# The low part of the key features made by Pool instead of DVE, in a random-feature attention stage

### What is the reference?

```python
def _kernel_feature_map(x, proj):
    z = jnp.einsum('bhtd,hdf->bhtf', x, proj)
    return jnp.exp(z - jnp.max(z, axis=-1, keepdims=True))
...
q_prime = _kernel_feature_map(q, proj)
k_prime = _kernel_feature_map(k, proj)
kv = jnp.einsum('bhtf,bhtd->bhfd', k_prime, v)
k_sum = jnp.sum(k_prime, axis=2)
z = 1.0 / (jnp.einsum('bhtf,bhf->bht', q_prime, k_sum) + 1e-06)
out = jnp.einsum('bhtf,bhfd,bht->bhtd', q_prime, kv, z)
```

### What does the change do?

Pool makes the low part of each key tile right behind the high part, and DVE's list loses its ten subtractions per pair. The two starting counts of `k_ready` move with them. The order of everything else stays.

```diff
-            def keys_hi(hp, t):
+            def split_k(hp, t):
                 pool.wait_ge(feat_ready, hp * (2 * NT) + (t + 3))
                 pool.wait_ge(kv_added, hp * NT + (t + 1))
                 nc.gpsimd.tensor_copy(k_hi[0:M, t % 2, :], feat[0:M, t % 2, :]).then_inc(k_hi_ready, 1)
-
+                pool.wait_ge(k_hi_ready, hp * NT + (t + 1))
+                nc.gpsimd.tensor_tensor(k_lo[0:M, t % 2, :], feat[0:M, t % 2, :], k_hi[0:M, t % 2, :].bitcast(F32),
+                                        ALU.subtract).then_inc(k_ready, 1)
+
+            pool.sem_inc(k_ready, 2)
...
                 for s in range(STEPS):
-                    keys_hi(hp, 2 * s)
-                    keys_hi(hp, 2 * s + 1)
+                    split_k(hp, 2 * s)
+                    split_k(hp, 2 * s + 1)
                     if hp and s < 3:
                         split_att(hp - 1, 2 + s)
...
-            def split_k(hp, t):
-                dve.wait_ge(k_hi_ready, hp * NT + (t + 1))
-                nc.vector.tensor_tensor(k_lo[0:M, t % 2, :], feat[0:M, t % 2, :], k_hi[0:M, t % 2, :].bitcast(F32),
-                                        ALU.subtract).then_inc(k_ready, 1)
-
...
                     maximum(hp, 2 * s + 1, 2 * s + 1)
-                    split_k(hp, 2 * s)
-                    split_k(hp, 2 * s + 1)
                     if hp and s < 3:
                         invert(hp - 1, 2 + s)
...
-            dve.sem_inc(k_ready, 2)
```

### Where does the old version spend its time?

How to read it: one execution, slowest core, us unless ns; L and a number is a source line. 1 busy time by engine, 2 the same in 40 slices (tenths; PEclk the granted TensorE clock), 3 DMA queues, 4 the chain that set the end, 5 groups by cost and what they waited for, 6 DMA issues and landing times. The chain is left out here.

```text
span 1596.7 us, 25363 instructions
## 1 busy us (share of the span) xinstructions
PE 1444.0 (90%) x9720; PEld 1347.9 (84%) x9720; DVE 797.5 (50%) x1517; ACT 549.3 (34%) x1241; POOL 260.2 (16%) x301
## 2 busy tenths in 40 slices
PE   5899899999998899999999999499999999589766
PEld 4688899999997798988988988399999999467543
DVE  7667333031412477777777777520202010289866
ACT  2358512121311364564664655420202010200143
POOL 0011000000000234334334323200000000144203
PEclk9999999999999899999999999799999999799979
DMA  8231443231413502202202203690101000888454
GB/s 224 35 90 33 147 124 102 69 104 60 136 42 104 138 8 75 62 27 76 62 27 76 63 14 124 232 200 27 59 26 59 26 7 26 259 229 209 132 129 130
DMA packets 142255, 150.51 MB, mean 94 GB/s; under 512 B 42645, under 2 KB 125605, under 8 KB 141779
## 3 DMA queue, kind: packets, MB, share of 16 engines
q1 hardware_dynamic: 140400, 144.11, 31.8%
q0 software_dynamic: 1760, 5.12, 1.2%
HBM read 99.89 MB, written 49.31 MB: 93 GB/s over the span
## 5 line engine op out<-in xcount | busy, mean ns | idle before, releaser
L1209 ACT ACTIVATE att_feat<-att_ps_z,att_neg_max 125x256 f32<-125x256 f32 x320 | 130.6, 479 | 186.7 <-DVE att_neg_max L1313 171.9
L1313 DVE TENSOR_REDUCE att_neg_max<-att_ps_z 125x2 f32<-125x512 f32 x160 | 103.3, 679 | 12.3 <-PE att_ps_z L1429 10.8
L132 PE MATMUL sage_ps_p<-sage_wn_hi,turned_hi 128*125 128x256 f32 x320 | 90.6, 283 | 17.6 <-DVE sage_wn_lo L1620 17.6
L1636 DVE TENSOR_TENSOR sage_mid<-sage_ps_s,sage_mean 125x256 f32<-125x256 f32 x40 | 17.0, 425 | 176.4 <-ACT sage_mean L1608 174.9
L1669 PE MATMUL sage_ps_a<-sage_p_hi,sage_adj 125*125 125x256 f32 x400 | 96.4, 281 | 0.0
L1671 PE MATMUL sage_ps_a<-sage_p_lo,sage_adj 125*125 125x256 f32 x400 | 96.3, 281 | 0.0
L132 PE MATMUL sage_ps_p<-graph_wide_hi,turned_hi 128*125 128x256 f32 x320 | 90.8, 284 | 4.7 <-PEq L92 2.8
L1318 DVE TENSOR_TENSOR att_k_lo<-att_feat,att_k_hi 125x512 fp32r<-125x512 f32 x80 | 64.9, 825 | 57.0 <-POOL att_k_hi L1164 57.0
L133 PE MATMUL sage_ps_p<-graph_wide_lo,turned_hi 128*125 128x256 f32 x320 | 90.4, 282 | 0.0
L133 PE MATMUL sage_ps_p<-sage_wn_lo,turned_hi 128*125 128x256 f32 x320 | 90.4, 282 | 0.0
L134 PE MATMUL sage_ps_p<-graph_wide_hi,turned_lo 128*125 128x256 f32 x320 | 90.2, 282 | 0.0
(11 more groups left out here) (273 smaller groups left out, 4444.5 us busy)
## 6 DMA issues: line engine op xcount, KB each, us to landing
sage_raw_f<-in_L_ffn_w SPq DMA_DIRECT2D x16, 512.0 KB, 4.0
adj_dram<-graph_adj SPq DMA_DIRECT2D x1, 5468.8 KB
sage_adj<-adj_dram SPq DMA_DIRECT2D x5, 1093.8 KB
att_raw_v<-v SPq DMA_DIRECT2D x8, 625.0 KB
oT_hi<-att_att_hi SPq DMA_DIRECT2D x40, 125.0 KB, 1.8
oT_lo<-att_att_lo SPq DMA_DIRECT2D x40, 125.0 KB, 1.9
turned_hi<-hT_hi SPq DMA_DIRECT2D x8, 625.0 KB
turned_lo<-hT_lo SPq DMA_DIRECT2D x8, 625.0 KB
```

Of the source, the lines that this page charges most:

```text
L132: pe.matmul(out, lh, rh, start=first, stop=False)
L1209: last = nc.scalar.activation(feat[0:M, t % 2, h * NF:(h + 1) * NF], ps_z[t % 2][0:M, h * NF:(h + 1) * NF], ACT.Exp, bias=neg_max[0:M, t % ...
L1313: nc.vector.tensor_reduce(neg_max[0:M, t % 2, :], ps_z[t % 2][0:M, :].rearrange("p (h f) -> p h f", h=2), AX_X, ALU.max, negate=True).then ...
```

### What were the times without the change?

| | before |
|---|---|
| time, median of 3 runs | 1602.73 us (1600.1 to 1603.12) |
| the profiled execution: its own time | 1598.6 us |
| its span in the profile | 1596.7 us |
| granted TensorE clock, mean of the span | 0.966 |
| TensorE (PE) busy | 1444.0 us, 90% |
| DVE busy | 797.5 us, 50% |
| ScalarE (ACT) busy | 549.3 us, 34% |
| Pool busy | 260.2 us, 16% |

### What happened to the run time?

Faster: a run takes 0.87% less time than it did.

| | before | after |
|---|---|---|
| time, median | 1602.14 us (1600.1 to 1603.12) | 1587.7 us (1585.47 to 1591.02) |
| ratio to before, 95% interval | 1 | 0.9913 [0.9892, 0.9934] |
| span of the profiled execution | 1596.7 us | 1583.6 us |
| DVE busy | 797.5 us | 737.3 us |
| Pool busy | 260.2 us | 357.0 us |

The kernel became 14.4 us (0.9%) faster; both medians are of four runs. The last line is read from the copy of the key-value product that ScalarE makes once in each pair: its first and its seventh start lie at 572.75 and 935.23 us before, at 571.99 and 920.67 us after, six periods apart.

What follows compares the result with a forecast made beforehand. TensorE was taken to set the pace in attention, busy 55.57 of 58 us per pair. Of 18.1 us of its waits (11.3 + 6.8), about 11 us would come back, giving 1592 us, between 1583 and 1603.

Steps and rivals of the forecast that it cites:

- the last two key tiles of a pair: Key half of attention: these tiles are also finished earlier; TensorE's 6.8 us wait for the keys' low part counted as recoverable.
- Pool just keeps up: Pool in attention: 4.0 us a step, 5.9 us in three steps splitting an output, against TensorE's 5.8 us.
- The price of Pool's subtraction: Pool's key tiles: 1.268 us per 125x512 subtraction against DVE's 0.825; with the cast, 2.0 us a tile.
- The mis-sized term: TensorE's waits in attention: a little over half of 18.1 us (11.3 + 6.8) comes back, about 11 us.
- the mechanism on DVE's side: DVE's order loses 64.9 us of subtractions and 57.0 us of standing; maxima can come about 2 us earlier per two-tile step.
- the passing on to the next stage's loads: After attention: the next stage's loads start from TensorE's last query product, so they move with it.
- a bound: Attention: taking work off DVE saves at most TensorE's idle time, about 2.4 us per pair, some 19 us over eight.
- a pair as 58 us and a step as 5.8 us: Attention: one head pair lasts 58 us, so one TensorE step is 58/10 = 5.8 us.
- The way to a slower kernel: Attention: Pool and DVE slow each other, feature buffers free late; 19 us lost, 1622 us; slower by over 0.2%: 0.11.

### Why was the prediction right, and what in it was too small?

**The main cause.** In the kernel before, DVE's list from the maxima of one key step to those of the next held two maxima, a stand in front of Pool's cast, two subtractions, a reciprocal and a split: 7.31 us in one such step, where the same step takes 6.30 us with nobody making the low part, and TensorE's average step there 5.58 us. The maxima came late, so ScalarE's features came late, so TensorE stood. The change took the stand and the subtractions out: ScalarE's wait for maxima fell from 171.9 to 68.7 us, and the wait of TensorE's weight loads for features from 26.6 to 7.4 us, about the 8.4 us that stay with nobody making the low part. That it is the length of the list, and not one item in it, is shown by three runs on the kernel before: with the subtraction left out and the stand kept it took 1573.4 us; with the stand left out and subtractions of the same size kept, 1572.0 us; and with everything kept but the reciprocal moved ahead of the subtractions, into the time of the stand, 1587.8 us, against about 1601 us unchanged. Either half alone fits under TensorE's step; the two together do not. The first two of these runs also spared TensorE its wait for the low part (8.5 us of its weight loads), so the part that the length of the list alone is shown to cost is the 12.8 us of the third.

**What Pool takes back.** With nobody making the low part (it stayed zero) the kernel took 1571.8 us, and a pair of heads 55.83 us, of which TensorE was at work for 55.75. So the release of DVE is worth about 29 us, and Pool's subtraction, 1357 ns a tile, takes 15.9 us of it back. The prediction had expected the last two key tiles of a pair to be finished earlier as well, and had counted the wait for the low part among what may come back; that step failed, for the wait grew, from 8.5 to 16.4 us of the weight loads. The prediction had also said that Pool just keeps up in the steps that split an output too. That was a little kind: in the key half of a pair Pool was busy for 26.74 of 30.35 us, ScalarE waited 59.1 us for a buffer that Pool had yet to read, and TensorE's matmuls 10.6 us for the low part. The price of Pool's subtraction, 1.268 us, was read from a row that is an addition of the same size in the kernel; the subtraction took 1.357 us in the mean. It is 1292 ns against 692 on DVE by the medians, 1.87 times as long; the Trainium skill's "GPSIMD Engine Reference", section "3.1 Elementwise — side-by-side cycle accounting", has 1.96 times for an addition of two inputs of 2048 elements, and the trace agrees with it roughly.

**The mis-sized term.** The direction, the mechanism on DVE's side (its order, not its busy share) and the passing on to the next stage's loads held, and the time lay inside the range. The gain was put at "a little over half" of 18.1 us, about 11; it was 14.4. The prediction had also set a bound: nothing that takes work off DVE can save more than TensorE's idle time, 2.4 us a pair and some 19 us in all. With nobody making the low part 29.3 us were saved. The 18.1 us (11.3 before the feature products and 6.8 before the key-value products) and the 2.4 us are the idle time of TensorE's matmul rows, and they are too small a measure of its stalls. In a pair of the kernel before, 60.41 us long, the matmuls count as busy for 57.98 us; in a pair with nobody making the low part, 55.83 us long, for 55.75, with the same 390 products: 2.2 of the 4.58 us of stall count as busy. Matmuls that follow each other start about 0.12 us apart and are recorded 0.28 us long, and the first after a stall 0.38 us, so each covers a part of the gap behind it. The weight loads took nearly the same time in both pairs (54.79 and 54.88 us), so that their free time carries the stall: 60.41 - 54.79 = 5.62 us before and 55.83 - 54.88 = 0.95 us with nobody making the low part, a difference of 4.67 us. Their waits for features and for the low part were 26.6 + 8.5 = 35.1 us where the matmul rows have 18.1. The Trainium skill's "Perfetto Trace Analysis", section "Identifying the Most-Contended Engine", says that the busy share of matmuls is no good measure of how near TensorE is to its peak, and names that of the weight loads beside the share of the peak arithmetic; the trace agrees, with 57.98 and 55.75 us of matmuls for the same products. What could be won was therefore about 29 us, and the change won half of it, 2.30 of 4.58 us in a pair (60.41 - 58.11). That 14.4 came out near 11 is in part luck: too little was thought to be free, and too large a share of it was thought to come back.

**A period that was not one.** The prediction took a pair as 58 us and a step as 5.8 us. That was the length of the stretch that had been asked for; from one copy of the key-value product to the next it was 60.41 us. The comparison "5.9 us of Pool against 5.8 us of TensorE" came out about right for the kernel after (58.11 us), by chance.

**The way to a slower kernel.** Pool and DVE slowing each other is real, but in this change little is left that can: DVE's subtractions are gone. With subtractions of the same size put back on DVE, on a spare tile and without use, beside Pool's, the kernel took 1607.0 us, 6 us more than the kernel before. Pool's cast went from 625 to 739 ns, and TensorE's wait for Pool from 10.6 to 25.6 us, while ScalarE's wait for maxima rose only from 68.7 to 85.2 us and TensorE's wait for features stayed (3.4 and 3.6 us). The longer list of DVE thus cost nothing at the features; that it was the mutual slowing that made Pool late is read from these rows and was not isolated by a run. The kernel after stands close to that way: Pool is full, and what delays it is paid.

**What was won and did not count.** The last copy of the key-value product came 17.1 us earlier (993.54 to 976.43 us), but the next stage began only 13.8 us earlier: its loads start from the last query product, 14.6 us earlier, so what the last pair won behind that product is off the path.

### What carries over to other kernels?

A helper engine's list is a loop: add up everything between one hand-over and the next, standing included, and compare it with the step of the engine that sets the pace; only the excess costs time, so two items may cost up to 29 us together and next to nothing each. Before work is moved to a slower engine, see whether something that is ready can be done in the stand: moving the reciprocal of three steps in a pair ahead brought 12.8 us, about as much as moving all eighty subtractions to Pool (14.4). Take the period from a mark that recurs, and TensorE's stall from its weight loads, not from its matmul busy time.

### What did the runs show of the hardware?

A DVE subtraction of two tiles in SBUF and Pool's casts and subtractions hold each other up, and a DVE reciprocal and Pool's do not. In the kernel after, Pool's key half shows it (timeline: start, us, engine, instruction):

```profile
734.88 0.73 POOL L1150 TENSOR_TENSOR att_att_lo<-att_att,att_att_hi 128x250 fp32r<-128x250 f32 x1
735.55 0.61 POOL L1164 CAST att_k_hi<-att_feat 125x512 fp32r<-125x512 f32 x1
736.25 2.38 POOL L1166 TENSOR_TENSOR att_k_lo<-att_feat,att_k_hi 125x512 fp32r<-125x512 f32 x1
738.57 0.61 POOL L1164 CAST att_k_hi<-att_feat 125x512 fp32r<-125x512 f32 x1
739.26 1.27 POOL L1166 TENSOR_TENSOR att_k_lo<-att_feat,att_k_hi 125x512 fp32r<-125x512 f32 x1
```

and DVE at that time:

```profile
719.58 1.71 DVE L1345 RECIPROCAL att_den<-att_den 128x250 f32<-128x250 f32 x1
...
736.25 1.23 DVE L1306 TENSOR_TENSOR att_wk_lo<-att_raw_k,att_wk_hi 128x1024 fp32r<-128x1024 f32 x1
```

Pool's subtraction that began together with DVE's, at 736.25 us, took 2.38 us instead of 1.27, and DVE's took its usual 1.23. In six pairs Pool met this DVE subtraction, in five with a subtraction (2.37 to 2.38 us) and in one with a cast (1.61 instead of 0.61 us, and DVE's took 2.36 there); how much of what Pool took back comes from this was not isolated. With Pool casting both tiles of a step first and DVE made to wait for both casts, it was DVE's instruction that was held: its mean was 2145 ns. The kernel before had it too: there, with DVE subtracting the keys, Pool's cast took 727 ns in the mean, and in the kernel after 625. The reciprocal at 719.58 us began while Pool subtracted (719.27 us, 1.29 us long) and both took their usual time; all forty reciprocals of this kernel took 1.70 to 1.72 us. The Trainium skill's "SBUF — State Buffer", section "Who interferes with whom", states the rule: a DVE instruction with two SBUF inputs contends with a GpSimd instruction that reads SBUF, one with a single input, outside the modes that use both ports, does not, and the one that comes first holds the other up. The 1.1 us that Pool lost fits DVE's 1.23 us.
